# Blocked DRAM layout, a reordered first chunk and a last chunk finished tile by tile in a macaron transformer block

### Which function is being tuned?

```python
def ffn(x):                          # HIDDEN = 384, weights int32 times 1/127
    gate, up = x @ wg.T, x @ wu.T
    return (silu(gate) * up) @ wd.T
def attention(x):                    # 16 heads of 64, causal, over 512 tokens
    xn = layernorm(x) * ln_gamma + ln_beta
    q, k, v = split(xn @ w_qkv.T)    # w_qkv: (3072, 128)
    return softmax(mask(q k.T / 8)) @ v @ w_out.T + b_out
x = x + 0.5 * ffn(layernorm(x))          # x: (8, 512, 128) float32
x = x + attention(layernorm(x))
x = x + 0.5 * ffn(layernorm(x))
```

### Which lines change?

In DRAM x becomes two blocks, each of the FFN weights one, the query and key weights four and the value weights two, each block being what one load reads. The host arranges them. In the first FFN the conversion of the gate weights goes from ACT to POOL, the first SiLU goes ahead of ACT's share of chunk 1's norm, DVE centres chunk 1 after it has written the low part of chunk 0's input, PE transposes chunk 1's input after all three up products, and two small filler products are dropped. DVE adds the attention outputs to the residual two reciprocals earlier. In the last FFN chunk 0's down products run tile by tile (all three hidden parts for the first 128 tokens, then for the others), into two banks, each tile with its own add and its own store.

```diff
 
 
 def build_program(nc):
-    x_d = nc.dram_tensor("x", [P, QT * P], FP32, kind="ExternalInput").ap()
-    wffn_d = nc.dram_tensor("w_ffn", [P, WJ * P], I32, kind="ExternalInput").ap()
+    x_d = nc.dram_tensor("x", [CHUNKS * P, CT], FP32, kind="ExternalInput").ap()
+    wffn_d = nc.dram_tensor("w_ffn", [3 * P, HID], I32, kind="ExternalInput").ap()
     vec_d = nc.dram_tensor("vectors", [P, 2], FP32, kind="ExternalInput").ap()
     bout_d = nc.dram_tensor("b_out", [P, CT], FP32, kind="ExternalInput").ap()
-    wqk_d = nc.dram_tensor("w_qk", [P, PAIRS * 2 * P], FP32, kind="ExternalInput").ap()
-    wv_d = nc.dram_tensor("w_v", [P, HEADS * DH], FP32, kind="ExternalInput").ap()
+    wqk_d = nc.dram_tensor("w_qk", [len(GROUPS) * P, PAIRS * 2 * P // len(GROUPS)], FP32, kind="ExternalInput").ap()
+    wv_d = nc.dram_tensor("w_v", [HEADS // VGROUP * P, SEQ], FP32, kind="ExternalInput").ap()
     wo_d = nc.dram_tensor("w_o", [P, PAIRS * P], FP32, kind="ExternalInput").ap()
     out_d = nc.dram_tensor("out", [P, QT * P], FP32, kind="ExternalOutput").ap()
 
...
         b_v, b_k = bank[0], bank[2]
 
         b_last = [bank[1][:, 0:CT], bank[0][:, 0:CT]]
+        b_last_down = [bank[6][:, CT:CT + P], bank[2][:, 0:P]]
 
         LAST = PAIRS - 1
 
...
 
         @block.sync
         def _(sp):
+            def block_of(dram, i):
+                return dram[i * P:(i + 1) * P, :]
+
             def load_x(c):
-                sp.dma_start(chunk(xres, c), chunk(x_d, c)).then_inc(x_loaded[c], 16)
+                sp.dma_start(chunk(xres, c), block_of(x_d, c)).then_inc(x_loaded[c], 16)
 
             def load_ffn(i):
                 cols = slice(i * HID, (i + 1) * HID)
-                sp.dma_start(wffn_i[:, cols], wffn_d[:, cols]).then_inc(ffn_loaded[i], 16)
+                sp.dma_start(wffn_i[:, cols], block_of(wffn_d, i)).then_inc(ffn_loaded[i], 16)
 
             def load_qk(i):
-                sp.dma_start(wqk[:, group_cols(i)], wqk_d[:, group_cols(i)]).then_inc(qk_loaded[i], 16)
+                sp.dma_start(wqk[:, group_cols(i)], block_of(wqk_d, i)).then_inc(qk_loaded[i], 16)
 
             def load_v(g):
-                sp.dma_start(wv[:, value_cols(g)], wv_d[:, value_cols(g)]).then_inc(v_loaded[g], 16)
+                sp.dma_start(wv[:, value_cols(g)], block_of(wv_d, g)).then_inc(v_loaded[g], 16)
 
             load_x(0)
             load_ffn(0)
...
             sp.dma_start(bout[:, :], bout_d).then_inc(bias_loaded, 16)
             load_v(1)
             sp.dma_start(wo[:, :, :].rearrange("p n d -> p (n d)"), wo_d).then_inc(o_loaded, 16)
-            for m in (CHUNKS, CHUNKS + 1):
-                sp.wait_ge(ffn_added, m - CHUNKS + 1)
-                sp.dma_start(chunk(out_d, chunk_of(m)), chunk(xres, chunk_of(m))).then_inc(stored, 16)
-            sp.wait_ge(stored, 16 * CHUNKS)
+            sp.wait_ge(ffn_added, 1)
+            sp.dma_start(chunk(out_d, 1), chunk(xres, 1)).then_inc(stored, 16)
+            for t in range(TC):
+                sp.wait_ge(ffn_added, 2 + t)
+                sp.dma_start(out_d[:, t * P:(t + 1) * P], xres[:, t * P:(t + 1) * P]).then_inc(stored, 16)
+            sp.wait_ge(stored, 16 * (1 + TC))
 
         @block.gpsimd
         def _(pool):
...
 
             pool.wait_ge(constants_ready, 1)
             factors(0)
+            pool.wait_ge(normed_ready[0], 1)
+            pool.wait_ge(ffn_loaded[0], 16)
+            pool.tensor_copy(wffn[:, 0:HID], wffn_i[:, 0:HID]).then_inc(gate_weights_ready, 1)
             factors(1)
 
             pool.wait_ge(normed_ready[0], 2)
...
                 act.activation(chunk(xres, c), b_first_sum[c], ACT.Copy, scale=FFN_SCALE).then_inc(input_sum_copied, 1)
 
             scaled_input(0)
-            act.wait_ge(ffn_loaded[0], 16)
-            act.activation(wffn[:, 0:HID], wffn_i[:, 0:HID], ACT.Copy).then_inc(gate_weights_ready, 1)
             normed(0)
             input_hi(0)
+            silu(0, 0)
             normed(1)
-            for j in range(HJ):
-                silu(0, j)
+            silu(0, 1)
+            silu(0, 2)
             input_hi(1)
             scaled_input(1)
             for j in range(HJ):
...
             norm(0, FFN_EPS)
             normed(0)
             dve.wait_ge(x_loaded[1], 16)
-            norm(1, FFN_EPS)
+            stats(1)
+            moments(1)
+            variances(1, FFN_EPS)
             input_lo(0)
+            centred(1)
             dve.wait_ge(ffn_loaded[1], 16)
             dve.tensor_copy(wffn[:, HID:2 * HID], wffn_i[:, HID:2 * HID]).then_inc(up_weights_ready, 1)
             normed(1)
...
             recips(3 * LAST, 0)
             maxima(3 * LAST + 1, 1)
             recips(3 * LAST, 1)
+            add_outputs()
             recips(3 * LAST + 1, 0)
             recips(3 * LAST + 1, 1)
-            add_outputs()
             maxima(3 * LAST + 2, 0)
             maxima(3 * LAST + 2, 1)
             copy_probs(3 * LAST)
...
             for j in range(HJ):
                 hidden(b, j)
             dve.wait_ge(sum_copied, CHUNKS)
-            for m in (a, b):
-                ffn_add(m)
+            ffn_add(a)
+            for t in range(TC):
+                dve.wait_ge(down_done, b + 1 + t)
+                tokens = xres[:, t * P:(t + 1) * P]
+                dve.scalar_tensor_tensor(tokens, b_last_down[t], FFN_SCALE, tokens, ALU.mult, ALU.add).then_inc(ffn_added, 1)
 
         @block.tensor
         def _(pe):
...
             pe.wait_ge(ident_ready, 2)
             input_residual(0)
             warm(1, bank[3])
-            warm(6, bank[3], P)
+            warm(4, bank[3], P)
             ffn_input(0)
             warm(5, bank[3], P)
             gates(0)
             up(0, 0)
             up(0, 1)
+            up(0, 2)
             ffn_input(1)
-            up(0, 2)
             for j in range(HJ):
                 down(0, j)
             gates(1)
...
             gate_up_hi(b, 2)
             gate_up_lo(b, 2)
             down(a, 2)
-            for j in range(HJ):
-                down(b, j)
+            for t in range(TC):
+                for j in range(HJ):
+                    pe.wait_ge(hidden_ready, HJ * b + j + 1)
+                    last = pe.matmul(b_last_down[t], h_f[:, j, t * P:(t + 1) * P], wdown[:, j * P:(j + 1) * P], start=j == 0, stop=j == HJ - 1)
+                last.then_inc(down_done, 1)
 
 
 def kernel(L0_attn_x, L0_attn_ln_gamma, L0_attn_ln_beta, L0_attn_w_qkv, L0_attn_w_out, L0_attn_b_out,
...
     gate_up = [np.asarray(w).T for w in (L0_ffn_w_gate, L0_ffn_w_up)]
     down = np.asarray(L0_ffn_w_down).reshape(P, HJ, P).transpose(2, 1, 0).reshape(P, HID)
     repeated = {
-        "w_ffn": np.ascontiguousarray(np.concatenate(gate_up + [down], axis=1)),
+        "w_ffn": np.ascontiguousarray(np.concatenate(gate_up + [down], axis=0)),
         "vectors": np.ascontiguousarray(np.stack([np.asarray(v) for v in (L0_attn_ln_gamma, L0_attn_ln_beta)], axis=1)),
         "b_out": np.ascontiguousarray(np.tile(np.asarray(L0_attn_b_out), (P, TC))),
-        "w_qk": np.ascontiguousarray(w_qkv[0:2].transpose(3, 1, 0, 2).reshape(P, PAIRS * 2 * P)),
-        "w_v": np.ascontiguousarray(w_qkv[2].transpose(2, 0, 1).reshape(P, PAIRS * P)),
+        "w_qk": np.ascontiguousarray(w_qkv[0:2].transpose(3, 1, 0, 2).reshape(P, len(GROUPS), -1).transpose(1, 0, 2).reshape(len(GROUPS) * P, -1)),
+        "w_v": np.ascontiguousarray(w_qkv[2].transpose(2, 0, 1).reshape(P, HEADS // VGROUP, SEQ).transpose(1, 0, 2).reshape(HEADS // VGROUP * P, SEQ)),
         "w_o": np.ascontiguousarray(np.asarray(L0_attn_w_out).reshape(P, PAIRS, P).transpose(2, 1, 0).reshape(P, PAIRS * P)),
     }
-    in_maps = [{"x": np.ascontiguousarray(x[c].reshape(QT, P, P).transpose(1, 0, 2).reshape(P, QT * P)), **repeated}
+    in_maps = [{"x": np.ascontiguousarray(x[c].reshape(CHUNKS, TC, P, P).transpose(0, 2, 1, 3).reshape(CHUNKS * P, CT)), **repeated}
                for c in range(NCORES)]
     nc = bacc.Bacc("TRN2", target_bir_lowering=False, num_devices=1)
     build_program(nc)
```

### Where does the old version spend its time?

How to read it: one execution, slowest core, us unless ns; L and a number is a source line. 1 busy time by engine, 2 the same in 40 slices (tenths; PEclk the granted TensorE clock), 3 DMA queues, 4 the chain that set the end, 5 groups by cost and what they waited for, 6 DMA issues and landing times.

```text
span 102.0 us, 2811 instructions; the slowest of 8 cores (100.5 to 102.0 us)
## 1 busy us (share of the span) xinstructions
PE 97.0 (95%) x1042; PEld 76.6 (75%) x1042; DVE 77.2 (76%) x298; ACT 74.0 (73%) x222; POOL 49.5 (49%) x92
## 2 busy tenths in 40 slices
PE   7987999999999999999999999999999999999990
PEld 2456975545658898898889889879879896877890
DVE  0647668848595899879779978989989979278651
ACT  5146397879998769976976996796697698584440
POOL 5305063364789755870984681194087063622000
PEclk9999999999999999999999999999999999999999
DMA  2889960000000000000000000000000000000003
GB/s 60 159 290 199 253 246 2 3 10 0 0 0 0 6 0 0 6 3 0 0 6 3 0 0 6 0 0 6 3 0 0 6 0 0 6 0 0 0 3 103
DMA packets 2318, 3.52 MB, mean 35 GB/s; under 512 B 384, under 2 KB 1408, under 8 KB 2304
## 3 DMA queue, kind: packets, MB, share of 16 engines
q1 hardware_dynamic: 2304, 3.34, 12.1%
HBM read 3.08 MB, written 0.26 MB: 33 GB/s over the span
## 4 chain that ended last, share of the span: by engine, by line
PE 78%; DVE 9%; DMA 5%; ACT 4%; issue 1%; SPq 1%
PE bank L899 16%; PE bank L832 14%; PE bank L858 9%; PE bank L793 6%; PE bank L725 6%; PE bank L926 5%; DMA xres<-x 5%; PE bank L727 4%; PE bank L726 4%; PE bank L753 4%; PE bank L812 4%; ACT prob L395 3%; PE bank L914 2%; PE bank L809 2%; DVE pt L606 2%; DVE xc L520 1%
## 5 line engine op out<-in xcount | busy, mean ns | idle before, releaser
L301 POOL TENSOR_SCALAR prob<-prob,rrec 128x128 f32<-128x128 f32 (+2 forms) x64 | 33.2, 532 | 28.8 <-DVE rrec L601 27.1
L395 ACT ACTIVATE prob<-bank,negm 128x128 f32<-128x128 f32 (+2 forms) x64 | 33.3, 538 | 6.3 <-DVE negm L595 6.0
L595 DVE CUSTOM_DVE_ANT_0 bank<-bank,mask 128x128 f32<-128x128 f32 (+2 forms) x64 | 29.6, 513 | 1.4 <-PE bank L832 1.3
L899 PE MATMUL bank<-pt,v 128*64 128x128 f32 (+1 forms) x288 | 19.4, 287 | 0.1
L899 PEld LDWEIGHTS bank<-pt,v 128*64 128x64 f32 x288 | 16.1, 137 | 3.8 <-issue 2.6
L402 ACT ACTIVATE pt<-bank 128x384 f32<-128x384 f32 (+1 forms) x24 | 12.0, 526 | 5.0 <-PE bank L858 5.0
L606 DVE COPY pt<-bank 128x384 f32<-128x384 f32 (+1 forms) x24 | 13.5, 597 | 2.6 <-PE bank L858 2.3
L395 ACT ACTIVATION_READ_ACCUMULATOR prob<-bank,negm 128x1 f32 x64 | 13.8, 215 | 0.0
L858 PEld LDWEIGHTS bank<-ident,prob 64*128 64x128 f32 x320 | 11.1, 139 | 2.5 <-issue 0.9
L858 PE MATMUL bank<-ident,prob 64*128 64x64 f32 x320 | 12.6, 226 | 0.0
L260 POOL TENSOR_TENSOR rstd<-vareps,minus_half 128x2 f32<-128x2 f32 x6 | 4.5, 752 | 12.9 <-DVE vareps L510 12.9
(11 more groups left out here) (91 smaller groups left out, 171.3 us busy)
## 6 DMA issues: line engine op xcount, KB each, us to landing
wqk<-w_qk SPq DMA_DIRECT2D x4, 256.0 KB, 7.7
wffn_i<-w_ffn SPq DMA_DIRECT2D x3, 192.0 KB, 4.9
wv<-w_v SPq DMA_DIRECT2D x2, 256.0 KB, 7.6
wo<-w_o SPq DMA_DIRECT2D x1, 512.0 KB, 8.5
xres<-x SPq DMA_DIRECT2D x2, 128.0 KB, 3.4
out<-xres SPq DMA_DIRECT2D x2, 128.0 KB, 2.0
bout<-b_out SPq DMA_DIRECT2D x1, 128.0 KB, 8.0
vec<-vectors SPq DMA_DIRECT2D x1, 1.0 KB, 4.8
```

The source lines that it names most:

```text
L301: last = pool.tensor_scalar(cols, cols, stat(rrec, s, i, h), 1.0, ALU.mult, ALU.mult)
L395: last = act.activation(prob[h][:, s % SLOTS, cols], b_s[s % SLOTS][h][:, cols], ACT.Exp, bias=stat(negm, s, i, h), scale=-1.0, accum_out= ...
L595: last = dve.tensor_tensor_reduce(tile, tile, mask[:, SEQ - P * (q + 1):], scale=-1.0, scalar=-MASKED, op0=ALU.add, op1=ALU.min, accum_out ...
L899: last = pe.matmul(into[half(h), dst], v_sb[:, g, kt, head * DH:(head + 1) * DH], turned.rearrange("p b q -> p (b q)"), start=start and kt ...
```

### How fast was the old version?

| | |
|---|---|
| time, median of 3 (lowest to highest) | 103.45 us (102.65 to 103.57) |
| profiled execution: its time, span of its slowest core (core 5) | 103.76 us, 102.0 us |
| spans of the other seven cores | 100.5 to 100.9 us |
| busy share of the span: PE, DVE, ACT, POOL | 95%, 76%, 73%, 49% |
| chain that ended last: PE, DVE, DMA, ACT | 78%, 9%, 5%, 4% |
| granted clock, all slices | 9 tenths or more (mean 1.000 on core 5) |
| issue to landing (median): x 128 KB, FFN weights 192 KB, stores of 128 KB | 3.4 us, 4.9 us, 2.0 us |
| packets on the queue | 2304, none of them over 8 KB |

### What was predicted before the run?

The prediction took PE to bound the long middle, so head and end savings pass almost whole to the end: 0.45 + 0.3 + 0.2 + 0.1, about 1.05 us off 103.45, giving 102.4 us, 8 in 10 between 101.3 and 103.3.

### What happened to the run time?

Run time stayed within half a per cent, down by 0.35%.

| | before | changed |
|---|---|---|
| time, median of 22 runs each (lowest to highest) | 103.12 us (102.65 to 104.15) | 102.71 us (102.47 to 104.93) |
| ratio, with its 95% interval | | 0.9965 (0.9948 to 0.9981) |
| profiled execution: its time, slowest core's span | 103.76 us, 102.0 us | 102.51 us, 100.7 us |
| spans of the eight cores in it | 100.5 to 102.0 us | 100.4 to 100.7 us |

The kernel became faster by 0.35%, with an interval that leaves 1.000 out. That is about a third of the 1.05 us that the sum promised. The two profiled executions make the difference look larger (1.3 us of span), because the execution profiled before holds a core whose second half of x came late.

What follows compares the result with a forecast made beforehand.

Steps and rivals of the forecast that it cites:

- the sum: Whole kernel: 0.45 + 0.3 + 0.2 + 0.1, about 1.05 us off 103.45 us.
- Head: First FFN, slowest core: centring moved behind the low part starts the first down product 0.4 to 0.5 us earlier; estimate 0.45 us.
- The high products up to 0.8 us earlier: First FFN: converting gate weights on POOL advances the high products by up to 0.8 us, but they then wait.
- the strongest way to a slower kernel: POOL gets weights late, holding its chunk 1 factors; three small stores delay the last: near 104.6 us; slower 0.07.
- Layout: Loads: same packets, but contiguous DRAM may bring the late half of x sooner; 0.3 us allowed on the slowest core.
- Adding the outputs early: Before the last reciprocals: the 0.69 us addition moves into an idle stretch of DVE, worth 0.1 us.
- the risk that was foreseen: Beside the early addition of the outputs: the normalising on POOL may start later; no size given.
- End: Last FFN: 16 down records still 1.99 us, add 0.42 to about 0.28 us, landing perhaps 0.1 us shorter; 0.2 us.

### Why was the prediction right in its direction and three times too large?

The forecast was 102.4 us from 103.45, a gain of 1.05 us, 0.49 for faster by over 1%. Measured were 102.71 us against 103.12 us, 0.35% by the ratio. The range of 101.3 to 103.3 us held the time, but it would have held 103.12 us as well, that is, no change at all. Part of the forecast's gain was in the starting value: the first three runs of before had a median of 103.45, 22 runs have 103.12. The main cause of the gain is the addition of the attention outputs: with it alone moved ahead of two reciprocals the span of the median core fell from 100.89 to 100.71 us, 0.18 of the 0.28 us that the median core gained in all (to 100.61). The rest of the gain is not cleanly divided: the last chunk finished tile by tile gave 0.08 us on the median core when it was alone and nothing by its stages in the whole change, and with the blocks in DRAM the slowest core lay 0.36 instead of 0.45 us behind the median one, a difference no larger than its noise.

- **Head, expected 0.45 us, found 0.05.** The step that failed: that the first down product starts 0.4 to 0.5 us earlier although the cast of the up weights stays behind the centring. The rearranged low part saves 0.39 us for the gate products, but the down products also need the up products, and those wait for DVE's cast, which still has statistics, low part and centring ahead of it: the same sum of DVE work as before. Where x landed late, the first down product came 3.19 us after the statistics of chunk 1 instead of 3.36; as a median over the cores it came at 8.62 us instead of 8.67. With the head's order changed alone the median core stayed at 100.88 us against 100.89. With the cast put ahead of the centring in the changed kernel the 3.19 us became 2.90, which shows that this cast was the brake.
- **The high products up to 0.8 us earlier.** Right, and right that PE would then wait for the low part: they started at 6.33 us instead of 7.10 (core 5 of both kernels). It cost nothing on POOL, which did the conversion in 0.50 us and then still stood 0.74 us until DVE had the variances of chunk 1 (core 1). So the risk named as the strongest way to a slower kernel, that POOL holds its own factors for chunk 1, did not come about.
- **Layout, expected 0.3 us on the slowest core, found 0.1 at most.** Right that the packets stay as they are (2304 with the layout alone) and that only the slowest core could gain: the median core had 100.90 us with the layout alone. The size came from one execution, in which one core had its x at 6.49 us and the others by 5.5. Over the runs of before, the slowest core lies 0.45 us behind the median one, not 1.2. Three kernels with blocks have 0.33 to 0.36 us. With the layout put back into the changed kernel it was 0.77 us and the gain was gone from the time (ratio 1.0002), though the kernel before, in the same rows, had 0.45 us in the same comparison. With rows four times as long the kernel took 106.85 us, so a wide spread in DRAM does act. How much the blocks have to do with the step from 0.45 to 0.36 us, and which loads carry it, these runs do not settle.
- **Adding the outputs early, expected 0.1 us, found 0.18.** The mechanism was right (0.69 us of addition into idle time of DVE) and mis-sized. DVE had stood 0.36 and 0.40 us for two sums of exponentials and PE 0.27 us for the addition. The value products came 0.28 us sooner; 0.10 us was lost again behind them, which fits the risk that was foreseen, later normalising on POOL: its last row ended 2.02 us behind the start of the value products instead of 1.93. This was the largest term that the runs bear out.
- **End, expected 0.2 us, found 0 to 0.08.** The premise that PE still issues 16 records in 1.99 us was false: taken by tiles, the third hidden part is needed after 8 records and not after 12, and they took 2.25 us. The last add ended 0.14 us later instead of earlier. Only the smaller store paid: the end came 2.02 us after the last add instead of 2.12, and 1.95 with the tail alone. Both together make the end of the changed kernel 0.04 us longer, and 0.04 us shorter with the tail alone, whose median core gained 0.08 us. With the products in the old order but still two adds and two stores, the last add ended 0.27 us earlier than in the changed kernel, and 0.24 us were lost again to the two stores issued back to back. From the start of the last products to the end it was 4.57 us there, 4.60 in the changed kernel and 4.56 before, so the split paid in neither order.
- **The sum.** It was read off one core with a late load, and added gains that only such a core can have to gains on the path of every core. The gains of the median core in the runs with one part each (head's order, addition, tail) are 0.01, 0.18 and 0.08 us, 0.27 in all, and the median core of the whole change gained 0.28. With means that are uncertain by 0.02 to 0.05 us each, so close an agreement is partly luck.

By the Trainium skill, page "DMA: Bandwidth & Descriptors", section "Latency and other measured facts", copies of 128 rows of 16 KiB lose rate at row pitches (the distance from one row to the next) of 2 MiB and more and still move 207 GB/s at 512 KiB. Here, with pieces of 1 to 2 KB, x already lands later when its pitch grows from 2 to 8 KB and that of every other padded tensor fourfold too: 6.78 us after its issue on one core instead of 3.8. The case differs in the size of the pieces, in the size of the tensors and in eight cores loading at once; for it the measurement decides. The section's advice to lay tiles out contiguously points the same way as the cores that lay more than 0.5 us behind the median core of their run: 3% with blocks, 5 to 13% with rows.

### What carries over to other kernels?

When an operation is moved ahead of another on one engine, ask what the next product still needs from that engine: if the moved-away work stays ahead of another operand of the same product, only the order of the waits has changed. In a kernel on many cores read the path of a typical core and that of the slowest one apart, over several executions: a part that shortens every core shows in the median core's span long before the ratio can show it, and a late load on one core of eight hides or feigns several tenths of a microsecond. Splitting the last tile finer can pay only if the operand that comes last is still needed last, and if the two stores do not then follow each other so closely that the second one's issue waits: here each of the two cost what the smaller add and store had gained.

### What did the runs show of the hardware?

- The time of one load varies by more than the stages that it feeds: the second half of x had landed by 5.1 to 6.5 us with the layout of before, and in other executions the up weights (7.73 us) or the down weights (8.96 us) were the late ones, each on one or two cores of eight.
- A late load can cost more than its own delay. With rows four times as long, PE of core 0 stood 2.30 us for the low part. It was busy 3.20 of 4 us up to 8 us and 2.22 of 4 us in the next four, and the mean granted clock was 0.70 there and 0.87 in the four after it, so part of both stretches ran at 1.2 GHz instead of 2.4, and single gate and up products took 0.41 us instead of 0.28. Its span was 104.3 us and core 1's, with x at 5.59 us, 100.6: 3.7 us for 2.84 us of later landing. The Trainium skill, page "TensorE: Matmul & The Clock Gate", section "What's actually happening", says that PE is throttled unless its activity releases it, and the rows agree.
- With the attention's weights put back to rows, one die's cores were granted 0.88 of the clock from 16 to 20 us and 0.81 from 20 to 24 us, with PE busy all the while, where a core of the other die had 1.00. The windows of core 6:

```profile
16.00:20.00 4.00, 4.00 (x19) 2.17 (x19) 2.83 (x14) 3.58 (x15) 1.37 (x3) 0.88 0.03 6
20.00:24.00 4.00, 4.00 (x25) 2.18 (x25) 2.74 (x12) 2.86 (x9) 1.92 (x5) 0.81 0.01 2
```

The Trainium skill, page "TensorE: Matmul & The Clock Gate", section "Seeing it yourself", tells of a limiter of peak current that takes a whole die to 13/16 of the clock, and the 0.81 of the row agrees. By its account the limit holds while the load lasts; here it was over before 28 us with PE still busy (4.00 of 4 us at a mean clock of 0.93 from 24 to 28 us, and 0.985 over the whole span). What set it off, and what ended it, was not tested.
